# A macaron stack of product-key, expert and FP4 layers: first norm in the setup block, shared head and tail of the product keys, decay output merged into the decay heads

### Which function is being tuned?

```
x = x + 0.5 * product_keys(layernorm(x))          # L0: twice, around favor attention
x = x + favor(layernorm(x))
x = x + 0.5 * product_keys(layernorm(x))
x = ... geglu experts, position attention, geglu experts, swiglu experts, rope attention, swiglu experts
x = x + 0.5 * fp4_ffn(layernorm(x))               # L3: twice, around decay attention
x = x + decay_attention(layernorm(x))
x = x + 0.5 * fp4_ffn(layernorm(x))

def product_keys(x):                              # 8 heads, 32 keys in each half, 16 best of 32 x 32
    x_norm = x * rsqrt(mean(x * x) + eps) * norm_w
    q = (x_norm @ wq).reshape(B, T, 8, 2, 128)
    sim = einsum('bthpd,hkpd->pbthk', q, keys)
    s1, i1 = top_k(sim[0], 16); s2, i2 = top_k(sim[1], 16)
    final_scores, pk = top_k(s1[..., :, None] + s2[..., None, :], 16)   # over the 256 sums
    hidden = gelu(x_norm . expert_down[idx]) * relu(final_scores)
    return sum_k hidden * expert_up[idx]

def decay_attention(x):                           # 16 heads of 64
    o = decayed causal attention of silu(q), silu(k), v
    o = (o - mean(o)) / sqrt(var(o) + eps)        # over each head's tokens and channels
    o = o * gn_w + gn_b
    return (o * sigmoid(x @ Wg)) @ Wo
```

### What does the change do?

1. The first norm of the first product-key call is put into the setup block: DVE runs it ahead of `pk_down` and `pk_simw`, and POOL's table waits for `affine`.
2. In the head of both calls PE turns one group, projects tile 0 from it without POOL's copy, and turns the other three after that. The first candidates are made by DVE (a comparison, an addition and a multiplication) and POOL (the rest), without ACT's `mark_below`, and ACT copies the first sums ahead of `read_least`.
3. In the tail of both calls DVE makes the weights of tile 14 (between masks 3 and 4 of the last tile) and adds the last pair. The last sum, its weights and its product go in halves. DVE measures the tiles of x for the next norm: eight ahead of the last weights, eight behind. `k.measured` is set, so the favor and the expert stage measure no more.
4. `decay_output` is gone as a block. Its work stands at the end of `decay_heads`: loads into buffers that are free by then, right after `rows_ps`; ACT's high part of wg in the unit NU - 4 and POOL's low part at its end; the gates of slots 0 and 1 in the last unit, of 2 and 3 after it, and from there always four slots ahead. The 32 slots are written out, in the order of the groups. The sigmoid is made as 0.5 * (tanh(x / 2) + 1), with the halves in scale and shift. Each group is added to x and measured, so the fp4 stage measures no more.
5. `cols` is declared as float32, with casts where it is used.

```diff
@@ -344,8 +346,14 @@
             constants(k, x_dram, load)
             block = inner.enter_context(nc.Block())
 
+            @block.scalar
+            def _(act):
+                n_.scales(act)
+
             @block.gpsimd
             def _(pool):
+
+                pool.wait_ge(n_.affine.sem, n_.affine.at(1))
                 for at in range(0, P, PK_K):
                     rows = slice(at, at + PK_K)
                     own = k.ident[rows, rows].unsqueeze(1 + (at // PK_K + 1) % 2).to_broadcast([PK_K, PK_K, PK_K])
...
             def _(dve):
+                n_.vector(dve)
 
...
@@ -484,7 +509,7 @@
                 if not last:
                     add_candidates(i + 1, 1 - odd)
                 pair(i, 0)
-                if not first:
+                if not first and not last:
                     weight(i - 1, 1 - odd)
...
             period(NT - 2, 0, ahead=False)
             period(NT - 1, 1, last=True, ahead=False)
-            pair(NT - 1, 3)
             add(NT - 2, 0)
             add(NT - 1, 1)
...
-            n_.tensor(pe)
-            project(0, 0)
+            n_.tensor(pe, (0,))
+            pe.wait_ge(n_.copied.sem, n_.copied.at(1))
+            nc.tensor.matmul(high_ps, k.xnT[:, 0:P], pk.simw[:], start=True, stop=True).then_inc(sim.sem, 1)
+            n_.tensor(pe, range(1, NG))
             turn(0, 0)
             turn(0, 1)
...
-            multiply(NT - 1, range(NCH))
+            multiply(NT - 1, range(NCH // 2))
+
+            pe.wait_ge(last_weighted.sem, last_weighted.at(1))
+            multiply(NT - 1, range(NCH // 2, NCH))
...
-            mark_below(0)
             read_sims(1, 1)
-            read_least(0, 0)
             read_sums(0, 0)
             read_sums(0, 1)
+            read_least(0, 0)
             period(0, 0, first=True)
...
+            act.wait_ge(combined.sem, combined.at(PK_PAIRS * NT))
+            act.wait_ge(weighted.sem, weighted.at(NT - 1))
+            nc.scalar.copy(added_sb[:, half_of(0)], comb_ps[0]).then_inc(added_out.sem, 1)
+            nc.scalar.copy(added_sb[:, half_of(1)], comb_ps[1]).then_inc(last_added.sem, 1)
             read_product(NT - 1, 1)
...
+            def add_first_candidates():
+                sims = sims2[:, 0]
...
+                nc.vector.tensor_tensor(cand[:, :, PK_K:2 * PK_K], sims[:, :, 1, :],
+                                        best[:, :, 0, 0:1].to_broadcast([P, PK_H, PK_K]), ALU.add)
+                nc.vector.drain()
+                nc.vector.tensor_tensor(cand[:, :, PK_K:2 * PK_K], cand[:, :, PK_K:2 * PK_K], not_best[:], ALU.mult)
+                nc.vector.drain()
+
...
                 for h in range(PK_H):
                     mask(i, odd, h)
                     if last:
+                        if h == 3:
+                            weigh(NT - 2, None)
                         continue
...
-            dve.wait_ge(added_out.sem, added_out.at(NT))
-            dve.wait_ge(gelu.sem, gelu.at(2 * NT))
-            dve.wait_ge(product.sem, product.at(NT - 1))
-            nc.vector.tensor_tensor(weights[:], added_sb[:], gelus[:, 1, :], ALU.mult).then_inc(weighted.sem, 1)
+            nc.vector.drain()
+            nc.vector.tensor_tensor(chosen[:, PK_H - 2, :], chosen[:, PK_H - 2, :], chosen[:, PK_H - 1, :],
+                                    ALU.add).then_inc(last_paired.sem, 1)
+            measure_added(range(NT // 2))
+            weigh(NT - 1, 0)
+            weigh(NT - 1, 1)
+            measure_added(range(NT // 2, NT - 2))
+            measure_added(range(NT - 2, NT - 1))
+            measure_added(range(NT - 1, NT))
+    k.measured = True
```

The output's parts, on SP, on PE and on DVE (`SLOTS` is 32, `AHEAD` 4):

```diff
+            sp.wait_ge(rows_ps.sem, rows_ps.at(NG))
+            sp.dma_start(wg, a["de_wg"]).then_inc(out_loaded.sem, 16)
+            sp.dma_start(wo, a["de_wo"].rearrange("(c p) d -> p c d", p=P)).then_inc(out_loaded.sem, 16)
+            sp.dma_start(gn_w, a["de_gn_w"]).then_inc(out_loaded.sem, 16)
+            sp.dma_start(gn_b, a["de_gn_b"]).then_inc(out_loaded.sem, 16)
+            sp.dma_start(mean_w, a["de_mean"]).then_inc(out_loaded.sem, 16)
...
+                if n + 1 == NU:
+
+                    pe.wait_ge(wg_low_ready.sem, wg_low_ready.at(1))
+                    pe.wait_ge(scaled.sem, scaled.at(NU))
+                    project_gates(0)
+                    pe.wait_ge(k_tok_out.sem, k_tok_out.at(NU))
+                    project_gates(1)
                 if n >= 1:
                     attend(n - 1)
             attend(NU - 1)
+
+            pe.wait_ge(weighted.sem, weighted.at(2 * NU))
+            project_gates(2)
+            project_gates(3)
+            pe.wait_ge(out_loaded.sem, out_loaded.at(80))
+            pe.wait_ge(moments.sem, moments.at(1))
+            nc.tensor.matmul(state_bank[:, 0:2 * G], mean_w, mom[:].rearrange("p a g -> p (a g)"), start=True,
+                             stop=True).then_inc(means.sem, 1)
+            for m in range(SLOTS):
+                project_out(m)
+                if m + AHEAD < SLOTS:
+                    project_gates(m + AHEAD)
...
+            def gate_heads(m):
+                g, i = divmod(m, NP)
+                b = g // (NG // B)
+                nc.vector.tensor_scalar(normed[:, m % 2, :], values[:, i, g * 512:(g + 1) * 512], scale[:, i, b:b + 1],
+                                        shift[:, i, b:b + 1], ALU.mult, ALU.add)
+                nc.vector.drain()
+
+                dve.wait_ge(gates.sem, gates.at(m + 1))
+                if m >= 2:
+                    dve.wait_ge(out.sem, out.at(m - 1))
+                nc.vector.scalar_tensor_tensor(y[:, m % 2, :], sg[:, m % AHEAD, :], 1.0, normed[:, m % 2, :], op0=ALU.add,
+                                               op1=ALU.mult).then_inc(gated.sem, 1)
+
+            def add(g):
+
+                dve.wait_ge(out.sem, out.at(NP * (g + 1)))
+                xs = k.x[:, g * GT:(g + 1) * GT, :].rearrange("p t d -> p (t d)")
+                nc.vector.tensor_tensor(xs, xs, out_banks[g % 2][:], ALU.add).then_inc(added.sem, 1)
+                nc.vector.drain()
+                measure(k, range(g * GT, (g + 1) * GT))
```

314 lines of the change are left out of this document (162 added, 152 removed).

### What does the profiler show before the change?

The page is one execution under the profiler, slowest core; times in us unless marked ns, Lnnn a source line. Parts: engine busy times, 40 slices in busy tenths (PEclk is TensorE's granted clock), DMA queues, the critical chain, the costliest instruction groups (busy, mean ns, idle before and its releaser), DMA issues. The chain is left out here.

```text
span 2303.5 us, 37372 instructions
## 1 busy us (share of the span) xinstructions
PE 1838.3 (80%) x11736; PEld 1434.4 (62%) x11767; DVE 1659.2 (72%) x4357; ACT 1156.1 (50%) x2156; POOL 1076.7 (47%) x950
## 2 busy tenths in 40 slices
PE   4777767967777689957997997889974589997945
PEld 3666654745666567736775885667862467776724
DVE  4888865868888687666777776667766656775675
ACT  3777744237777565524555553335542156665321
POOL 3899971239999755502554661004641321111013
PEclk8999989979999889977997998999996789999877
DMA  3000000000000034305432440005420000000000
GB/s 120 1 0 0 0 8 5 3 1 1 0 0 0 1 97 119 98 5 133 129 112 61 133 123 29 1 0 122 125 80 0 24 5 1 2 2 20 1 1 18
DMA packets 57147, 90.99 MB, mean 40 GB/s; under 512 B 8664, under 2 KB 19736, under 8 KB 56880
## 3 DMA queue, kind: packets, MB, share of 16 engines
q1 hardware_dynamic: 57008, 89.25, 13.8%
HBM read 87.34 MB, written 1.88 MB: 39 GB/s over the span
## 5 line engine op out<-in xcount | busy, mean ns | idle before, releaser
L1025 POOL TENSOR_TENSOR unit_hid_low<-unit_hid,unit_hid_high 128x512 fp32r<-128x512 f32 x272 | 352.7, 1297 | 279.0 <-ACT unit_hid_high L1201 279.0
L790 DVE SCALAR_TENSOR_TENSOR pk_chosen<-bank,pk_least,pk_sums 128x1024 f32<-128x1024 f32 x256 | 324.5, 1277 | 41.9 <-issue 14.4
L670 ACT COPY pk_sums<-bank 128x1024 f32<-128x1024 f32 x256 | 259.2, 1013 | 161.1 <-PE bank L559 160.6
L465 POOL TENSOR_TENSOR pk_chosen<-pk_chosen 128x1024 f32<-128x1024 f32 x128 | 302.8, 2378 | 2.6 <-DVE pk_chosen L790 2.3
L559 PE MATMUL bank<-pk_pick,pk_sim_both 128*128 128x512 f32 x512 | 190.4, 454 | 133.0 <-DVE pk_chosen L790 131.9
L1082 PE MATMUL bank<-unit_x_high,units_high 128*128 128x512 f32 x544 | 222.0, 408 | 20.6 <-ACT unit_gact L1194 8.3
L1083 PE MATMUL bank<-unit_x_low,units_high 128*128 128x512 f32 x544 | 216.9, 399 | 0.0
L1084 PE MATMUL bank<-unit_x_high,units_low 128*128 128x512 f32 x544 | 216.8, 399 | 0.0
L1201 ACT CAST unit_hid_high<-unit_hid 128x512 fp32r<-128x512 f32 x272 | 166.8, 613 | 60.5 <-DVE unit_hid L1351 31.5
L559 PEld LDWEIGHTS bank<-pk_pick,pk_sim_both 128*128 128x128 f32 x512 | 79.5, 195 | 188.2 <-DVE pk_chosen L790 179.1
L1194 ACT ACTIVATE unit_gact<-bank,units_small 128x512 f32<-128x512 f32 x136 | 93.7, 689 | 103.8 <-PE bank L1084 101.8
(11 more groups left out here) (396 smaller groups left out, 4439.6 us busy)
## 6 DMA issues: line engine op xcount, KB each, us to landing
unit_comb<-comb_dram SPq DMA_DIRECT2D x136, 256.0 KB, 3.3
unit_comb<-comb_dram SPq DMA_DIRECT2D x272, 128.0 KB, 3.1
raw<-in_geglu_units SPq DMA_DIRECT2D x3, 774.0 KB, 6.9
raw<-in_swiglu_units SPq DMA_DIRECT2D x3, 768.0 KB, 9.4
dh_w<-in_de_w SPq DMA_DIRECT2D x1, 1024.0 KB, 6.1
out_x<-x_res SPq DMA_DIRECT2D x1, 1024.0 KB, 5.1
raw<-in_geglu_units SPq DMA_DIRECT2D x1, 967.5 KB, 10.5
raw<-in_swiglu_units SPq DMA_DIRECT2D x1, 960.0 KB, 11.7
```

What stands on the lines that cost most here:

```text
L465: nc.gpsimd.tensor_tensor(chosen[:, 2 * c, :], chosen[:, 2 * c, :], chosen[:, 2 * c + 1, :], ALU.add).then_inc(paired.sem, 1)
L670: nc.scalar.copy(sums_sb[:, b, :].rearrange("p (e n) -> p e n", e=2), sums_ps[:, 2 * b:2 * b + 2, :]).then_inc(sums_out.sem, 1)
L790: nc.vector.scalar_tensor_tensor(chosen[:, h, :].rearrange("p (e n) -> p e n", e=2), sums_ps[:, 2 * b:2 * b + 2, :], least2[:, odd, h:h + ...
L1025: nc.gpsimd.tensor_tensor(hid_low[:, i % HB, :], hid[:, i % HB, :], hid_high[:, i % HB, :].bitcast(FP32), ALU.subtract).then_inc(hidden.se ...
```

### What were the times without the change?

| | |
|---|---|
| runs | 2298.70, 2298.82, 2304.89 us (median 2298.82) |
| profiled execution | 2305.25 us, span 2303.5 us |
| PE | 1838.3 us busy (80%), 11736 instructions |
| PEld | 1434.4 us (62%) |
| DVE | 1659.2 us (72%), 4357 |
| ACT | 1156.1 us (50%), 2156 |
| POOL | 1076.7 us (47%), 950 |
| granted PE clock, mean | 0.914 |
| setup | 0 to 22.9 |
| product keys, favor, product keys | 22.9 to 340.9, to 489, to 800.9 |
| experts and the attentions between | 800.9 to about 1716 |
| fp4, decay heads, decay output, fp4 | about 1716 to 1836.7, to 2119.3, to 2194.5, to 2303.5 |

### Did it help?

The edit saved 1.2% of the run time.

The changed kernel took 2274.85 us (median; 2271.1 to 2275.5) against 2300.8 us for the kernel before (2298.7 to 2304.9): 26.0 less by the medians. The ratio of the runs is 0.9882, 95% interval 0.9862 to 0.9901, which would be 27 us. In two later comparisons it came to 0.9861 (0.9844 to 0.9878) and 0.9882 (0.9862 to 0.9902). The forecast was a saving of 29.3 and a time of 2269.5; the measured time lies inside its range of 2257 to 2282, and the saving is 3.3 smaller than forecast.

What follows compares the result with a forecast made beforehand. No engine's total was taken to bound the kernel, but short serial stretches between pipelined ones. The terms 4.35 + 4.0 + 2 × 0.55 + 0.8 + 2 × 3.45 + 12.1 = 29.3 took 2298.8 to 2269.5 us, range 2257 to 2282.

Steps and rivals of the forecast that it cites:

- Setup and first head: Setup block and first product-key head: table and normalising exclude each other, sims 2.15, candidates 1.2, first mask 1.0 earlier; 4.35 us together.
- rival A: Setup: GpSimd's table and the norm run side by side, block ending at about 25; 2264 us; chance 0.15.
- Second head: Head of the second product-key call: product 1.8 earlier, plus 1.2 and 1.0 as in the first; 4.0 us, bounds 2.5 and 5.
- Tails: Ends of both product-key calls: later masks against an earlier last pair and overlapping halves; 0.55 us gain each, bounds −1.5 and +1.5.
- Rival C: Tails of both calls: masks 2 later and measuring on the path, so they get longer; 2273.5 us; chance 0.13.
- Norms: Expert and fp4 norms that no longer measure: the square root's table load is late next; 3.45 us each.
- rival D: Favor's loads late by the whole saving, the expert stage's unit weights late next, the 3.45s hidden; 2277 us; chance 0.06.
- Favor: Start of favor: the last load, landing at 349.8, hides most of the 3.45; 0.8 us left, bounds 0 and 3.45.
- Decay output: Decay attention's output: 4.5 ahead of the first slot, 32 slots of 1.59, one half-clock loss of 2.95; 12.1 us saved.
- Rival B: Output slots: the vector engine sets them, each costing 0.25 more through waiting, 8 us lost; 2277.5 us; chance 0.17.
- Rival E: Output stage: the tensor engine stays at half clock throughout, making the kernel slower at 2318 us; chance 0.03.
- I carry the saving over unchanged: Whole kernel: the saving summed on the profiled execution (2305.25 us) was taken unchanged from the median, 2298.8, 6.4 lower.

Runs made afterwards that it cites:

- version with four tiles: Changed kernel with GpSimd's table early, favor's loads split, the gap before output slots filled, four instead of eight tiles measured ahead: 2263.7 us against 2296.9 before, 0.9839.

### Why was the prediction right, point by point?

1. **Setup and first head**: 4.35 forecast, 5.8 seen (5.7 to 5.9 in the traces of the changed kernel). The mechanism is as written. The table and the normalising do exclude each other, as the earlier trace rows had it, and rival A is out: the block would have ended at 25. The mis-sized terms: the serial sum was 1.2 too long (the pair was done in 9.80, not in 10.8, and the block's end came at 27.6, not 28.8), and the candidates gained 1.7 instead of 1.2 (4.48 from sims to first MAX8, 6.18 before). Sims took 3.92 after the block's start, not 3.65.
2. **Second head**: 4.0 forecast, 3.85 seen (the second call's block began 8.87 earlier and its first mask 12.72).
3. **Tails**: 0.55 each forecast. Against the two tails of before, the changed kernel's are 3.8, 1.4 and 1.9 shorter in the first call and 0.6, 0.5 and 0.2 in the second. The second was right in its total. The first was mis-sized: before, it ran in a stretch at 0.64 (311 to 319) and its last product at half clock, and I had read only the second call's rows. Two terms in it were too small and cancel: the last eight masks take 2.5 to 3.1 longer in the second call (1.25 to 2.0 forecast; the weights alone took 2.02, since a GpSimd pair was under way), and from the last mask to the next stage it is 3.1 to 3.5 less, not 1.8 to 2.6. These differences hang on one trace: in the kernel with the decay stage alone, whose tails are those of before, the same masks took 14.0 instead of 12.6 and the second tail 27.0 instead of 26.3. Rival C, tails that get longer, is out against both.
4. **Norms**: 3.45 for the experts, 3.46 seen; rival D, by which it would have been hidden, is out there. For fp4 3.45: the root comes 3.46 earlier after the stage's start, and 3.2 of it are left at the next table load. The Trainium skill's 1.38 us of draining behind a load ("ScalarE: Activation LUTs", "What ACT_TABLE_LOAD costs") does not show: the root starts 0.01 after its load of 1.28 has ended.
   **Favor**: +0.8 forecast. The step "only 350.62 − 349.8 = 0.8 is left" failed in two ways. 350.62 is GpSimd's row; PE's own projection stood at 350.26, so that by the prediction's own landing at 349.8 only 0.5 was left for PE. After the stage's start it came at 9.38 before, and at 9.44, 8.68 and 9.17 in the three traces of the changed kernel, released by the last load each time. So the loads bind it, as forecast, and the gain there is −0.1 to 0.7. What I had left out is what stands behind it: the four projections took 3.54, 3.78 and 3.26 instead of 2.20, and the whole start came to 16.67, 17.70 and 16.40 instead of 16.95. Over the seven traces that start in this way it is 15.9 to 18.4, on the mean 0.3 longer than before.
   Why the projections met the half clock is open. PE had been idle for 3.2, 2.2 and 2.7 us before them, and for nothing before the change. In the first of these traces the granted clock is 1.00 while PE waits (337.6 to 340.6) and 0.55 over the projections. But in the second it is 0.50 from 335.0 on, while PE still turns tiles, and stays there until 352, so that the wait for the loads can't have brought it down.
5. **Decay output**: 12.1 forecast; 13.02 + 62.9 became 4.43 + 57.3, which is 14.2, less 0.7 that the last statistics come later after the stage's start (281.8 before, 282.5 in the three traces of the changed kernel): 13.5. The estimates of 4.5 ahead of the first slot, of 1.59 a slot and of one loss at half clock all hold: 57.4 was the sum, 57.3 the trace. The gates delayed the last attends by 1.4 (the interval of 1.02 that became 2.42), close to the 1.5 that I gave them. That only 0.7 of it is left at the last statistics comes from the stage ahead of these rows; why is open, and the length up to there differs by 3 us between traces of kernels that share its code (280.6 to 283.8). Rival B did not come: equal lines of neighbouring slots are 1.58 to 1.59 apart (2113.51, 2115.09, 2116.68), and the vector engine holds PE only in the slots behind a group's adding (0.45 at 2152.85). Rival E did not come either, but its half clock is there in the first two slots.

Against the terms, the change lost 0.2 to 1 us in each of the product-key loops that it does not touch: 17.76 a tile in the first call before and 17.72 in the second, 17.77 to 17.79 after. That is there in all traces with the new product keys and in none without. The clock isn't it, since it was 1.00 from 100 to 300 us in the trace of the changed kernel. What causes it is open.

That the total came so close is in part luck. Read against the trace of before, the parts add up to about 33 us in the first trace of the changed kernel, 4 more than the sum of 29.3: the heads 1.3, the tails 3.3 and the output 1.4 more, favor and the fp4 norm 0.7 less, and the loops 1.2 that no term had. In the other two traces they come to about 30 and 31. But the medians are only 26.0 apart. The step that let this through is "I carry the saving over unchanged". The profiled run of before was 4.4 above its kernel's median and that of the changed one 3.8 below its own, so 34.2 between them is 26.0 between the medians. The runs of before beside the experiments go from 2294.3 at a mean clock of 0.923 to 2309.6 at 0.911, which is over half of what the change is worth.

### What carries over to other kernels?

Where a wait goes, ask not only what is late next but also what the engines do until then: an engine that idles may come back slower, as ahead of the output slots, and an engine that comes earlier may run into an operation that excludes it. Where two such operations stand close together, a wait in the code that puts the short one first should serve better than leaving it to 0.14 us; no run here tried it. Before pricing one of two equal places, read both: one of them may have stood at another clock. And before carrying a sum from a trace to a time, ask where in its kernel's runs the traced one lies.

### What did the runs show of the hardware that I had not expected?

- A VectorE operation of 16 columns (0.17) took 1.05 and 1.34 while GpSimd worked on its table: size does not protect an operation from this wait.
- In favor, a VectorE operation of 16 columns took 1.44 (331.45) while GpSimd only set memory (1.38, from 331.49), with no operand to read; both ended within 0.03. The experts' norm shows the same, 0.95 beside a memset of 0.96 (788.40 and 788.37).
- The order of start decided 4.2 us: 0.69 for squares that began 0.86 and 0.39 before GpSimd's addition (336.85 and 337.24 in the version with four tiles), 4.91 for one that began 0.14 behind it.
- 15 additional matmuls in an idle gap of 4 us made the output slots 2.4 us shorter.
